# Residual put on the score diagonal, the causal mask moved to GpSimd, five PSUM banks at the start, and the four batches written out in new orders

**Profile.** The page is one execution under the profiler, slowest core; times in us unless marked ns, Lnnn a source line. Parts: engine busy times, 40 slices in busy tenths (PEclk is TensorE's granted clock), DMA queues, the critical chain, the costliest instruction groups (busy, mean ns, idle before and its releaser), DMA issues.

```text
span 324.8 us, 5347 instructions
## 1 busy us (share of the span) xinstructions
PE 300.1 (92%) x1656; PEld 241.5 (74%) x1672; DVE 258.8 (80%) x609; ACT 130.8 (40%) x260; POOL 208.9 (64%) x271
## 2 busy tenths in 40 slices
PE   2979999999999799999999799999999799999972
PEld 1868878777897688767797688867788688877751
DVE  3998679998877679998877679999886758877764
ACT  4734454444432354445342354444343234333220
POOL 0435557789655857778763956778863836778631
PEclk9998999999999999999999999999999989999989
DMA  6943212212201811122210731112220000000012
GB/s 223 396 181 114 83 27 72 67 65 68 65 34 65 282 41 37 68 81 71 83 48 32 228 127 32 65 65 65 65 97 32 32 0 2 33 34 32 32 38 94
DMA packets 14845, 26.58 MB, mean 82 GB/s; under 512 B 1648, under 2 KB 2032, under 8 KB 14832
## 3 DMA queue, kind: packets, MB, share of 16 engines
q1 hardware_dynamic: 14832, 26.42, 23.9%
HBM read 18.02 MB, written 8.39 MB: 81 GB/s over the span
## 4 chain that ended last, share of the span: by engine, by line
PE 51%; DVE 25%; issue 15%; ACT 4%; POOL 2%; DMA 2%; SPq 0%; DVEq 0%; ACTq 0%; POOLq 0%
PE ps_item L316 20%; PE ps_att L330 15%; PE ps_ffn L363 4%; DVE u L581 3%; PE ps_had L348 3%; DVE y L616 3%; PE ps_had L349 3%; PE ps_ut L339 3%; DVE z L569 3%; DVE h_max L593 2%; DVE z_mean L575 2%; ACT ut_hi L453 2%; DVE ut_lo L587 2%; DMA kt_raw<-ctx_dram 2%; PE ps_qt L356 1%
## 5 line engine op out<-in xcount | busy, mean ns | idle before, releaser
L330 PE MATMUL ps_att<-q_hi,a_hi 128*128 128x512 f32 x144 | 62.6, 434 | 0.0
L330 PE MATMUL ps_att<-q_lo,a_hi 128*128 128x512 f32 x144 | 59.3, 412 | 0.0
L316 PE MATMUL ps_item<-kt_hi 128*128 128x512 f32 (+3 forms) x192 | 48.4, 373 | 11.1 <-ACT kt_hi L432 5.7
L798 POOL TENSOR_TENSOR y<-y,z 128x512 f32<-128x512 f32 x31 | 40.0, 1291 | 28.1 <-DVE y L616 28.1
L330 PE MATMUL ps_att<-q_hi,a_lo 128*128 128x512 f32 x144 | 56.9, 395 | 0.0
L444 ACT CAST q_hi<-q_full 128x512 fp32r<-128x512 f32 x32 | 19.9, 621 | 84.1 <-DVE q_full L562 84.1
L544 DVE TENSOR_TENSOR a_lo<-ps_item,a_hi 128x512 fp32r<-128x512 f32 (+3 forms) x48 | 26.4, 554 | 26.5 <-ACT a_hi L440 26.5
L316 PEld LDWEIGHTS ps_item<-kt_hi 128*128 128x128 f32 x192 | 33.1, 195 | 18.5 <-ACT kt_hi L432 7.1
L769 POOL TENSOR_TENSOR q_lo<-q_full,q_hi 128x512 fp32r<-128x512 f32 x32 | 42.7, 1334 | 5.2 <-ACT q_hi L444 5.2
L316 PE MATMUL ps_item<-kt_hi,kt_lo 128*128 128x512 f32 (+3 forms) x192 | 43.2, 348 | 0.0
L316 PE MATMUL ps_item<-kt_lo,kt_hi 128*128 128x512 f32 (+3 forms) x192 | 43.0, 346 | 0.0
(11 more groups left out here) (73 smaller groups left out, 578.0 us busy)
## 6 DMA issues: line engine op xcount, KB each, us to landing
kt_raw<-ctx_dram SPq DMA_DIRECT2D x32, 256.0 KB, 5.1
x_raw<-x_dram SPq DMA_DIRECT2D x32, 256.0 KB, 2.8
out_dram<-y SPq DMA_DIRECT2D x32, 256.0 KB, 2.0
w_raw<-weight_dram SPq DMA_DIRECT2D x4, 256.0 KB, 5.3
ident<-ident_dram SPq DMA_DIRECT2D x1, 64.0 KB, 3.4
had<-had_dram SPq DMA_DIRECT2D x1, 64.0 KB, 3.5
mask<-mask_dram SPq DMA_DIRECT2D x1, 64.0 KB, 4.3
```

What stands on the lines that cost most here:

```text
L316: last = nc.tensor.matmul(ps[:, 0:n], l[:, c, P * j:P * j + P], r[:, c, first:end], start=(n_step == 0), stop=(n_step == len(steps) - 1))
L330: last = nc.tensor.matmul(ps_att[i % 2][:], l[:, at:at + P], r[:, j, :], start=(n == 0), stop=(n == 3 * i + 2))
L798: nc.gpsimd.tensor_tensor(y[:, i % 4, :], y[:, i % 4, :], z[:, i % 4, :], ALU.add).then_inc(y_done, 1)
```

**Starting point.**

- time, median of 3 runs: 324.95 us (324.05 to 325.74)
- the profiled execution: 326.62 us, span of the core 324.8 us
- granted TensorE clock, mean: 0.983
- PE busy: 300.1 us (92%)
- VectorE (DVE) busy: 258.8 us (80%)
- GpSimd (POOL) busy: 208.9 us (64%)
- ScalarE (ACT) busy: 130.8 us (40%)
- chain that ended last: PE 51%, DVE 25%, issue 15%, ACT 4%, POOL 2%, DMA 2%

**Reference program.**

```python
    def _L0_xattn_ref(Q, K):
        scores = jnp.einsum('btd,bsd->bts', K, K)
        mask = jnp.tril(jnp.ones((Lq, Lq), dtype=scores.dtype))
        scores = scores * mask[None, :, :]
        Q_proj = jnp.einsum('bts,bsd->btd', scores, Q)
        return Q + Q_proj

    def _L0_ffn_ref(x, weight):
        H = jnp.asarray(_hadamard(IN_FEATURES))
        xh = x @ H
        xq = _quantize_activations(xh)      # 4 bits, scale by the row's largest magnitude / 7
        wq = _ternary_quantize_ste(weight)
        return jnp.einsum('bsi,oi->bso', xq, wq)
    x = x + _L0_xattn_ref(_layernorm(x, axis=-1), ctx_1024)
    x = x + _L0_ffn_ref(_layernorm(x, axis=-1), L0_ffn_weight)
    return x
```

**Modification.**

- The residual leaves VectorE and GpSimd. The attention's right operand is now x minus its mean, split into `x_hi` and `x_lo`; the scores' rows are scaled by the key row's `rstd` as they are split; and std + 1 is added on the score diagonal (`add_diagonal`), so that the attention bank holds x - mean plus its normalised value plus the attention. ScalarE copies it out with the mean added (`keep_z`), and VectorE makes both halves of the first Hadamard stage (`butterfly`). The mean of z is that of x and isn't computed again. `values`, `x_sum`, `residual`, `means`, `lower_half` and `upper_half` are gone.
- The mask is multiplied by GpSimd into the finished high and low parts in SBUF, two operations a tile, instead of by VectorE in PSUM before the split.
- The row scale divides by the largest magnitude alone; the row's norm only sets a floor.
- The first five items use five banks. The first three are made together, contraction chunk by chunk, as the chunks land. The items' order changes: (0, 512:1024) before (3, 384:640). The thresholds of the weight (`below`) move to GpSimd, and weight row sums and transposes move behind tiles 1 and 2 of the first batch.
- Orders on all engines are new, and the batches are written out, without the hardware loop. Tile 0 of x, the mask and the identity are loaded by ScalarE's DMA queue; SyncE then loads the second half of the keys, x and the weight.

```diff
-ITEMS = ([(j, P * j, HALF) for j in range(HT - 1)] + [(HT - 1, HALF - P, HALF + P)]
-         + [(j, HALF, L) for j in range(HT - 1)] + [(HT - 1, HALF + P, L)] + [(j, P * j, L) for j in range(HT, NT)])
+POOL_CONSTS = 7
+
+
+
+
+ITEMS = [(0, 0, HALF), (1, P, HALF), (2, 2 * P, HALF), (0, HALF, L), (3, 3 * P, HALF + P),
+         (1, HALF, L), (2, HALF, L), (3, HALF + P, L), (4, HALF, L), (5, HALF + P, L), (6, HALF + 2 * P, L), (7, HALF + 3 * P, L)]
 NI = len(ITEMS)
 SLOTS = NT + 2
 
-FRONT_A = [[(0, 5), (0, 6)], [(0, 7)], [(0, 9)], [(0, 10)], [(0, 11)], [], [], [],
-           [(1, 0)], [(1, 2), (1, 3)]]
-FRONT_B = [[], [(0, 8)], [], [], [], [], [], [],
-           [(1, 1)], [(1, 4)]]
 EARLY = 5
 
 
 UNITS = [[], [], [0], [1], [2], [3, 4], [5, 6], [7], [], []]
-POOL_UNITS = (4, 5)
...
+        first_banks = [*ps_item, ps_ut, ps_had, ps_ffn]
+
+        def item_parts(b, k):
 
             _, first, end = ITEMS[k]
             cols = slice(item_base(k), item_base(k + 1))
-            return ps_item[k % 2][:, 0:end - first], a_hi[:, cols], a_lo[:, cols]
+            at_start = isinstance(b, int) and b == 0 and k < EARLY
+            ps = first_banks[k] if at_start else ps_item[k % 2]
+            return ps[:, 0:end - first], a_hi[:, cols], a_lo[:, cols]
...
-            load_x(0, 0)
-            for k in range(2):
-                load_w(k)
             for n in range(NC, NU):
                 load_kt(0, n)
-            for k in range(2, NC):
+            for j in range(1, 5):
+                load_x(0, j)
+            sp.dma_start(had[:], had_in).then_inc(had_in_sem, 16)
+            for k in range(NC):
                 load_w(k)
-            load_x(0, 1)
-            for j in range(2, NT):
+            for j in range(5, NT):
                 load_x(0, j)
-            with sp.Fori(0, B - 1) as b:
-                batch(b, False)
-            batch(B - 1, True)
+            for b in range(B):
...
+            def first_items():
+
+                for c in range(NC):
+                    pe.wait_ge(kt_hi_done, c + 1)
+                    for k in range(3):
+                        j, first, end = ITEMS[k]
+                        nc.tensor.matmul(item_parts(0, k)[0], kt_hi[:, c, P * j:P * j + P], kt_hi[:, c, first:end],
+                                         start=(c == 0), stop=False)
+                    pe.wait_ge(kt_lo_done[0], c + 1)
+                    for k in range(3):
+                        j, first, end = ITEMS[k]
+                        nc.tensor.matmul(item_parts(0, k)[0], kt_hi[:, c, P * j:P * j + P], kt_lo[:, c, first:end],
+                                         start=False, stop=False)
+                        last = nc.tensor.matmul(item_parts(0, k)[0], kt_lo[:, c, P * j:P * j + P], kt_hi[:, c, first:end],
+                                                start=False, stop=(c == NC - 1))
+                        if c == NC - 1:
+                            last.then_inc(item_done, 1)
+
...
+                attention(b, 0, 0, 3)
+                item(b, 5)
+                item(b, 6)
+
+                item(b, 7)
+                attention(b, 1, 0, 6)
+                if first:
+                    pe.wait_ge(ident_in_sem, 16)
+                transpose_u(b, 0)
+                item(b, 8)
+                if first:
+                    pe.wait_ge(had_r_done, 4)
+                hadamard(b, 0)
+
+                transpose_u(b, 1)
+                item(b, 9)
+                attention(b, 2, 0, 3)
+                transpose_q(b, 0)
+                attention(b, 2, 3, 9)
+                if first:
+                    weight_row()
+                hadamard(b, 1)
+                if first:
+                    weight_transposes()
+                else:
+                    ffn(b, 0)
+
+                for i in range(3, 5):
+                    transpose_u(b, i - 1)
+                    item(b, i + 7)
+                    if first and i == 3:
+                        pe.wait_ge(wt_copied, 2)
+                        ffn(b, 0)
+                    attention(b, i, 0, i + 1)
+                    transpose_q(b, i - 2)
+                    attention(b, i, i + 1, 3 * i + 3)
+                    hadamard(b, i - 1)
+                    ffn(b, i - 2)
+
+                for i in range(5, NT):
+                    attention(b, i, 0, 2)
+                    transpose_u(b, i - 1)
+                    attention(b, i, 2, 2 + i)
+                    transpose_q(b, i - 2)
+                    attention(b, i, 2 + i, 3 * i + 3)
+                    hadamard(b, i - 1)
+                    ffn(b, i - 2)
+
+                transpose_u(b, NT - 1)
+                if not last:
+                    item(b + 1, 0)
+                    transpose_q(b, NT - 2)
+                    hadamard(b, NT - 1)
+                    item(b + 1, 1)
+                    ffn(b, NT - 2)
+                    transpose_q(b, NT - 1)
+                    item(b + 1, 2)
+                    item(b + 1, 3)
+                    ffn(b, NT - 1)
+                    item(b + 1, 4)
+                else:
+                    transpose_q(b, NT - 2)
+                    hadamard(b, NT - 1)
+                    ffn(b, NT - 2)
+                    transpose_q(b, NT - 1)
+                    ffn(b, NT - 1)
+
+            first_items()
+            item(0, 3)
+            item(0, 4)
+            for b in range(B):
+                batch(b, b == B - 1)
...
             def item(b, k):
-                ps, hi, _ = item_parts(k)
+                ps, hi, _ = item_parts(b, k)
+                j = ITEMS[k][0]
                 if has_diagonal(k):
-                    act.wait_ge(masked, diagonals_before(b, k) + 1)
+                    act.wait_ge(diag_done, diagonals_before(b, k) + 1)
                 else:
                     act.wait_ge(item_done, NI * b + k + 1)
-                nc.scalar.copy(hi, ps).then_inc(item_hi, 1)
-
-            def values_hi(b, i):
-                act.wait_ge(q_done, NT * b + i + 1)
-                nc.scalar.copy(q_hi[:, i, :], q_full[:, i % 2, :]).then_inc(q_hi_done, 1)
+                nc.scalar.activation(hi, ps, ACT.Copy, scale=rstd[:, j:j + 1]).then_inc(item_hi, 1)
+
+            def centre_hi(b, i):
+                act.wait_ge(neg_mean_done, NT * b + i + 1)
+                nc.scalar.activation(x_hi[:, i, :], x_raw[:, i, :], ACT.Identity,
+                                     bias=neg_mean[:, i:i + 1]).then_inc(x_hi_done, 1)
+
+            def keep_z(b, i):
+
+                act.wait_ge(att_done, NT * b + i + 1)
+                if not (isinstance(b, int) and b == 0 and i < 4):
+                    act.wait_ge(y_done, NT * b + i - 3)
+                nc.scalar.activation(z[:, i % 4, :], ps_att[i % 2][:], ACT.Identity, bias=mv[:, i, 0:1]).then_inc(z_done, 1)
 
             def square(b, i):
-                act.wait_ge(z_mean_done, NT * b + i + 1)
-                nc.scalar.activation(junk[:], z[:, i % 4, :], ACT.Square, bias=z_mean[:, i, 0:1],
+                act.wait_ge(z_done, NT * b + i + 1)
+                nc.scalar.activation(junk[:], z[:, i % 4, :], ACT.Square, bias=neg_mean[:, i:i + 1],
                                      accum_out=z_sq[:, i:i + 1]).then_inc(sq_done, 1)
 
...
+            act.dma_start(x_raw[:, 0:1, :], x_rows[:, 0:1, :]).then_inc(x_in_sem[0], 16)
+            act.dma_start(mask[:], mask_in).then_inc(mask_in_sem, 16)
+            act.dma_start(ident[:], ident_in).then_inc(ident_in_sem, 16)
...
-            def mask_item(b, k):
-
-                if has_diagonal(k):
-                    ps = item_parts(k)[0]
-                    dve.wait_ge(item_done, NI * b + k + 1)
-                    nc.vector.tensor_tensor(ps[:, 0:P], ps[:, 0:P], mask[:], ALU.mult).then_inc(masked, 1)
+            def add_diagonal(b, k):
+
+                ps = item_parts(b, k)[0]
+                j = ITEMS[k][0]
+                dve.wait_ge(item_done, NI * b + k + 1)
+                dve.wait_ge(gain_done, NT * b + j + 1)
+                nc.vector.scalar_tensor_tensor(out=ps[:, 0:P], in0=ident[:], scalar=gain[:, j:j + 1], in1=ps[:, 0:P],
+                                               op0=ALU.mult, op1=ALU.add).then_inc(diag_done, 1)
 
             def split_item(b, k):
-                ps, hi, lo = item_parts(k)
+                ps, hi, lo = item_parts(b, k)
+                j = ITEMS[k][0]
                 dve.wait_ge(item_hi, NI * b + k + 1)
-                nc.vector.tensor_tensor(lo, ps, f32(hi), ALU.subtract).then_inc(item_lo, 1)
-
-            def item(b, k):
-                mask_item(b, k)
-                split_item(b, k)
+                nc.vector.scalar_tensor_tensor(out=lo, in0=ps, scalar=rstd[:, j:j + 1], in1=f32(hi), op0=ALU.mult,
+                                               op1=ALU.subtract).then_inc(item_lo, 1)
 
             def statistics(b, i):
                 dve.wait_ge(x_in_sem[i], 16 * b + 16)
-                nc.vector.bn_stats(bn[:, i, :], x_raw[:, i, :])
-
-            def mean_variance(i):
-
 ```

(199 more changed lines are left out.)

564 lines of the change are left out of this document (256 added, 308 removed).

**Estimate beforehand.** TensorE was taken to bound the kernel, busy 300.1 of 324.8 us, with its matmuls unchanged. Gains of 6.5 (opening), 4.5 (batch ends) and 1 (tail) sum to 12 us, so 313 us, 80% range 307 to 319.

**Effect.** The edit saved 5.2% of the run time.

The kernel after takes 308.25 us (median of 4 runs, 307.95 to 309.12) against 325.35 us of the kernel before (4 runs, 324.05 to 326.61): ratio 0.948, 95% interval 0.944 to 0.952, faster by 17.1 us. The profiled execution took 307.99 us with a span of 306.2 us; that of before took 326.62 us with 324.8 us.

What follows compares the result with a forecast made beforehand.

Steps and rivals of the forecast that it cites:

- the opening: Kernel start to first attention: fifth item 4 us earlier, weight wait gone, about 8 us less 1.5 of VectorE waits: 6.5 us.
- the batch ends: Three ends between batches: lighter VectorE and new orders return 1.5 us of TensorE idle time at each, 4.5 us.
- the tail: Last attention step to its transposes: 2.2 us becomes about 1.3; with one row scale operation less, 1 us gained.
- the one wait of 1.71 us: Batch ends: TensorE waits 1.71 us for a low part, with two banks in turn.
- VectorE's lighter load: Normalisation of 1.0 us, z sum and two GpSimd passes a tile go; claimed to matter only where TensorE waits for them.
- The wait of 2.08 us for the ternary weight: Opening, after the fifth item: TensorE's wait (2.1 us) leaves the path; the weight's 2.7 us of matmuls move behind attention.
- The rival: ScalarE's new copy delays transposes 0.5 us at 32 tiles, plus written-out code stalls: 16 us back, 329 us; slower: 0.06.

**Why the forecast of 313 us held, and where its sum was off.**

The measured time of 308.25 us lies within the 307 to 319 us forecast, 4.75 us below the point; the direction and the mechanism, fewer waits of TensorE over unchanged matmuls, were right. The sum was 6.5 us from the opening, 4.5 from the batch ends and 1 from the tail, 12 in all; 17.1 us were measured. Counted between equal points of work and without falls of TensorE's clock, the traces give 3.5, 8.6 and 2.1 us, 14.2 in all. The other 2.9 us are left to falls of the clock that the kernel after no longer has, and to the spread between executions.

**What made the kernel faster.** The matmuls are the same; TensorE waits less. The largest part is the batch ends, three times 2.86 us, counted between equal points of work (74.92 to 72.06 us from tile 5 of one batch to tile 5 of the next). 1.63 us of that is one wait at the seam between batches: the low split of a score item stood on VectorE behind a normalisation and a half-sum, 3.0 us together, though its high part had been ready for 3.1 us, and the matmuls that needed its bank stood still 1.87 us. Shown by a run: with only that split moved ahead, in the kernel before, a middle batch took 73.3 us and the time fell from 324.85 to 319.0 us. The new order has VectorE wait for ScalarE there instead.

**The batch ends were put at 1.5 us each; they were 2.86.** This is the term that was mis-sized. The forecast took the one wait of 1.71 us and returned most of it. It left out two things. One is the other 1.2 us a middle batch, which no run isolated. In a middle batch with only the split moved, weight loads waited 1.7 us for the low part of the transposed u and 1.6 us for the quantised values; in the kernel after it was 0.3 and 0.7 us, against one new wait of 0.7 us of a score item. That the lighter VectorE is behind it was argued, not shown. With idle VectorE work put back where VectorE waits anyway, a middle batch was at 73.32 us again, which agrees with it but falls in other slots. The orders on all engines and the mask's move to GpSimd are rivals that no run tried. The other is the clock: behind the third seam wait in the profiled run of the kernel before the granted clock averaged 0.50 from 260 to 262 us, the 1.2 GHz level, with attention matmuls 0.43 us apart in place of 0.23, and that stretch took 1.67 us more than its neighbours. The traces of the kernel after and of the kernel with only the split moved have no such fall in the middle. These are single executions, and the fall didn't follow every such wait.

**VectorE's lighter load was said to matter only where TensorE waits for it.** Right in the main. Two idle passes a tile put back into the new kernel cost 31.8 us where they stand between the half-sums and the row maximum (340.01 us), and 6.6 us where VectorE waits for z anyway (314.88 us). VectorE was busy 63.6 and 57.7 us of a middle batch in these, before the change 62.1. So the same two passes cost five times as much in one place as in the other. Part of that is that they ran longer there, 48.4 us in all against 35.7. By amount alone the load isn't nothing either: 6.6 us is over a third of the 17.1 us gained, 2.7 of it in the opening and 1.26 in each middle batch.

**The opening was put at 6.5 us; it was 5.3.** The five items were expected 4 us earlier and came 3.55 earlier, although the first matmul started 0.94 us later. With whole items that wait for all four chunks, in two banks in turn, the first attention step came at 22.97 us in place of 17.45, and the kernel took 314.24 us. But 4.05 us of that is the later start, at 9.06 us in place of 5.01, where the kernel before started at 4.07. So the run shows the worth of starting on each chunk, and not how the 3.55 us divide between five banks, interleaving and the clock. The clock did rise sooner, as forecast: steps of 512 columns kept the slow pace of 0.43 us until about 9 us in place of 13. The wait of 2.08 us for the ternary weight did go, but a wait of 1.06 us for the weight's diagonals came behind tile 2. Of the 5.3 us, about 1.8 is a fall of the clock behind the weight's wait; three of the four traces with the old opening have it (granted clock 0.50), and the one without it reached tile 5 at 59.74 us in place of 61.56. What loading the first tile of x, the mask and the identity through ScalarE's queue is worth, and whether it makes the first matmul late, wasn't tried.

**The tail was put at 1 us; it was 2.1, and 3.0 in the trace.** Two parts: the last batch from tile 5 to its last attention step is 0.8 us shorter (21.13 to 20.32 us), and the path behind it 1.3 us (14.7 to 13.4 us). The trace of before has 15.7 us for that path, since the clock fell in it: its last Hadamard matmuls follow at 0.21 us behind a wait of 1.40 us. In two traces with the same tail and the same wait they follow at 0.12 us, and the path is 14.7 us. The forecast counted only the copy and one half-sum in place of z, mean and half-sum, 1.3 us from the end of the last attention step to its transposes in place of 2.2; it took 1.7. It left out the last batch itself. Changing the order of transposes and Hadamard matmuls alone in the kernel before changed the time by nothing measurable (324.56 against 324.85 us), so the order isn't shown to be any part of it; the shorter chain on VectorE is the reason left, and wasn't tried.

**The rival, a new wait of 0.5 us at each tile and stalls of written-out code.** Neither came. TensorE waited 2.1 us in all for the quantised values, 2.4 before. The written-out batches alone changed nothing: 325.23 against 324.85 us.

**What to carry to other kernels.**

Where two engines share a chain of operations, look at what stands in the queue in front of the operation that frees a bank, not at how busy the engine is: one split moved ahead was worth 5.9 us, while the same two idle passes a tile cost 1.0 or 0.2 us a tile by where they stood. Cut two traces at points of equal work on the bounding engine before explaining a difference; busy shares don't tell where it went. Then look whether the clock fell in a stretch, and compare with a second trace of the same code: here such falls made a tail's gain look like 2.2 us that was 1.3. At the start of a kernel, work that can use each chunk as it lands is a gain that is carried to the end: 5.52 us of later attention were 5.52 us at tile 5.

**What the runs showed of the hardware.**

The same VectorE operation takes up to three times as long beside GpSimd. Instructions on u: the half-sum in the kernel before, with both inputs in SBUF, then the two of the kernel after, with one input in PSUM; duration in ns, lowest, median, highest.

```profile
L581 DVE SCALAR_TENSOR_TENSOR u<-z,z_mean x32: 472/476/1491, 30.8 to 311.1; 128x256 f32<-128x256 f32 x32
```

```profile
L678 DVE SCALAR_TENSOR_TENSOR u<-ps_att,mv,z x32: 452/483/485, 22.9 to 293.9; 128x256 f32<-128x256 f32 x32
L680 DVE SCALAR_TENSOR_TENSOR u<-ps_att,mv,z x32: 468/475/479, 23.3 to 294.3; 128x256 f32<-128x256 f32 x32
```

At the seam shown above the normalisation and the half-sum took 1.50 and 1.49 us while GpSimd ran its own passes of 1.29 and 1.45 us over SBUF, in place of 0.52 and 0.47 at best. So the wait at the seam was long partly because GpSimd worked beside it. All eleven half-sums of over 900 ns overlap a pass of GpSimd over SBUF, and the other 21 took 489 ns or less. Once the half-sums read the attention bank in PSUM, none of 64 was stretched, though some 50 of them ran beside instructions of GpSimd too. The Trainium skill, "SBUF — State Buffer", section "Who interferes with whom", says that a VectorE instruction with two SBUF inputs contends with a GpSimd instruction that reads SBUF, and that one with at most one SBUF input, outside the two-port modes, doesn't; by that rule, this trace agrees, 1491 ns against at most 485.

Waits of 1.4 to 2.1 us of TensorE were at times followed by a fall of the granted clock to 0.50, and at times not. Each entry is one profiled execution of the kernel before, as it was or with the one edit named:

| wait before | fell | didn't fall |
|---|---|---|
| 2.0 to 2.1 us, ternary weight | kernel before, with written-out batches, with the tail reordered | with the split moved |
| 1.7 to 1.8 us, seam | third seam of the kernel before (260 to 262 us), first with written-out batches | the other seams of both |
| 1.4 us, last Hadamard matmuls | kernel before (314.8 to 316.8 us), with the tail reordered | with the split moved, with written-out batches |

Where it fell between two batches, the stretch took 1.5 to 1.7 us longer. So a single trace can't tell what a change did to the clock.
